# Squares of the later norms on ScalarE, new orders of the steps, and other PSUM banks for the last tile

### What is the reference?

```
x = x + attention(layernorm(x))          # causal, one head of 256, scores of 2048 x 2048
x = x + depool(rmsnorm(layernorm(x)) @ W_in.T + b_in, patches of ctx, patch lengths)
x = x + fp8_gemm(layernorm(x)) + bias    # rows rounded to e4m3, product in f32, result bf16
```

### Which lines change?

Three things. The statistics of the second and third norm of each tile (one `bn_stats` and one `bn_aggr` on VectorE) go: x1 and x2 are written with a row sum (`accum_out`), ScalarE sums (sum - 256 x)^2 over the row, and the factor 1/256^3 is put into the variance; the mean of the third norm is a small operation of GpSimd, for the last tile of VectorE. The last tile's `turn_y` and `h` use S_B[0] and S_B[1] in place of Y_B, its `turn_q` and `ffn` T_B[0] and T_B[1] in place of Q_B, and its ffn result is taken from PSUM by VectorE. And the times, lags, moves and dummy counts are others: the dummies are 253 where they were 220. The lists of moves are left out here.

```diff
-TURNS = [9, 7, 6, 10, 4, 8, 13, 11, 7, 12, 12, 10, 10, 11, 8, 28]
+TURNS = [9, 7, 6, 10, 4, 8, 13, 11, 7, 12, 12, 10, 10, 11, 8, 29]
...
- 'exp': [5.4, 6.0, 9.1, 9.4],
- 'turn_p': [10.5, 13.6, 15.7, 17.0],
- 'pv': [14.9, 17.5, 19, 19.4],
+ 'exp': [5.4, 6.0, 9.2, 9.5],
+ 'turn_p': [10.5, 13.6, 15.7, 17.6],
+ 'pv': [14.9, 17.5, 19, 19.8],
...
- 'ACT': {'S': 0.2,
+ 'ACT': {'attn_out': 2,
+         'x2': 2,
+         'S': 0.2,
...
-FIRST_HOT = 84
+FIRST_HOT = 74
...
- 'turn_w': [0, 0, 0, 45],
+ 'turn_w': [0, 2, 0, 49],
...
- 'turn_x': [15, 8, 5, 0],
- 'proj': [0, 0, 1, 0],
- 'score': [15, 15, 4, 1, 0, 0, 0, 0, 0, 0, 0, 0, 0, 0, 0, 0],
- 'turn_p': [0, 17, 0, 4, 0, 0, 0, 0, 0, 0, 1, 1, 0, 2, 2, 0]}
+ 'turn_x': [19, 8, 5, 0],
+ 'proj': [8, 1, 7, 0],
+ 'score': [12, 31, 0, 0, 0, 0, 0, 4, 0, 0, 0, 2, 2, 0, 0, 0],
+ 'turn_p': [0, 17, 0, 0, 0, 0, 0, 0, 0, 0, 0, 1, 0, 9, 2, 0]}
...
+        def y_bank(a):
+            return S_B[0] if a == TILES - 1 else Y_B
+
+        def h_bank(a):
+            return S_B[1] if a == TILES - 1 else Y_B
+
+        def q_bank(a):
+            return T_B[0] if a == TILES - 1 else Q_B
+
+        def f_bank(a):
+            return T_B[1] if a == TILES - 1 else Q_B
...
+        def row_mean(eng, st):
+            c = norm_cols(st).start
+            eng.wait_ge(x2_ready, st[1] + 1)
+            eng.tensor_scalar(mv[:, c, 0:1], xsum[:, c:c + 1], 1.0 / D, 0.0, ALU.mult, ALU.add).then_inc(mean_ready, 1)
...
+                elif kind in ("attn_out", "x2"):
+                    c = norm_cols(st).start
+                    act.wait_ge(x1_ready if kind == "attn_out" else x2_ready, a + 1)
+                    if var_no[st] >= 1:
+                        act.wait_ge(var_ready, var_no[st])
+                    act.activation(junk[:, :], X[:, ORDER[a], :], ACT.Square, scale=-float(D), bias=xsum[:, c:c + 1],
+                                   accum_out=mv[:, c, 1:2]).then_inc(var_ready, 1)
...
-                    if a >= 1:
+                    if a == TILES - 1:
+                        pe.wait_ge(s_freed, len(s_use))
+                    elif a >= 1:
                         pe.wait_ge(x2_ready, a)
...
-                    if a >= 1:
+                    if a == TILES - 1:
+                        pe.wait_ge(t_freed, len(t_use))
+                    elif a >= 1:
                         pe.wait_ge(f_ready, a)
...
-                                             ALU.mult, ALU.add).then_inc(x1_ready, 1)
-                    dve.wait_ge(x1_ready, a + 1)
-                    row_stats(st, X[:, t, :], norm_cols(st).start)
+                                             ALU.mult, ALU.add,
+                                             accum_out=xsum[:, TILES + a:TILES + a + 1]).then_inc(x1_ready, 1)
...
                 elif kind == "store" and a >= TILES - TAIL:
+                    dve.wait_ge(ffn_done, a + 1)
+                    dve.wait_ge(nan_step, 2 * (a + 1))
+                    dve.tensor_scalar(F1[:, a % 2, :], f_bank(a)[:, 0:D], ss[:, 0:1], nanf[:, a % 2, 1:2],
+                                      ALU.mult, ALU.add).then_inc(f_ready, 1)
                     finish_rows(dve, a)
```

More of the change, by code:

```diff
@@ L46 @@
  'top': 5.7}
[L48 to L52, removed]
+AT_FIRST = {'score': [1], 'top': 2, 'exp': [1.4], 'turn_p': [9.8], 'pv': [15.1], 'attn_out': 17.0}
+HEAD = [-91.7, -69.2, -67.9, -60.9, -55.3, -43.1, -35.8, -53.2, -60.6, -49.9, -47.6, -39.9, -30.9, -26.2,
+ -28.6, -27.7, -26.0, -12.0, -10.2, -12.2, -9.6, -48.4, -48.2, -34.6, -26.6, -40.2, -34.6, -9.0,
+ -3.9, -2.2, 3.0, 8.4, -27.4, -19.3, -17.9, -14.3]
 LAG = {'PE': {'fix': -0.5,
@@ L57 @@
         'pv': 0,
-        'turn_y': -0.5,
+        'turn_y': -0.7,
         'h': -0.3,
         'turn_q': -1.1,
-        'ffn': -1.3},
- 'ACT': {'S': 0.2,
+        'ffn': -1.4},
+ 'ACT': {'attn_out': 2,
+         'x2': 2,
+         'S': 0.2,
          'T': -0.2,
@@ L75 @@
          'top': 0.9,
-         'turn_y': -0.6,
+         'turn_y': -0.7,
          'z': -1.7,
-         'bits': 0,
+         'bits': 0.1,
          'fix': -1.0,
-         'quant_k': -0.4},
+         'quant_k': 0},
  'POOL': {'blend': 2.0,
           'N': -0.5,
-          'xn': 1.0,
-          'square': 1.0,
+          'xn': 0.7,
+          'square': 0.5,
           'bits': -0.8,
-          'store': 0.4,
-          'quant_k': 0.7,
+          'store': 0.6,
+          'quant_k': 1.4,
           'patch': 1.0,
@@ L133 @@
[L133 to L146, removed]
@@ L147 @@
-        [('pv', 14, 0), ('turn_y', 13, 0)], [('turn_p', 14, 2), ('exp', 15, 3)],
-        [('turn_p', 15, 0), ('turn_p', 14, 2)], [('turn_p', 15, 1), ('pv', 14, 2)],
+        [('turn_x', 3, 1), ('turn_x', 3, 0)], [('proj', 3, 0), ('score', 2, 0)],
+        [('turn_p', 1, 0), ('proj', 3, 0)], [('fix', 0, 0), ('top', 2, 0)],
+        [('score', 3, 0), ('weigh', 0, 1)], [('turn_p', 1, 1), ('score', 3, 0)],
+        [('score', 3, 1), ('turn_p', 1, 1)], [('proj', 3, 1), ('score', 3, 1)],
+        [('turn_p', 2, 0), ('weigh', 0, 6)], [('fix', 0, 2), ('fix', 0, 1)],
@@ new lines @@
+        [('fix', 0, 3), ('proj', 3, 3)], [('fix', 0, 4), ('fix', 0, 3)],
+        [('weigh', 0, 8), ('fix', 0, 4)], [('weigh', 0, 11), ('weigh', 0, 10)],
+        [('pv', 2, 0), ('fix', 0, 6)], [('weigh', 0, 12), ('fix', 0, 7)],
+        [('turn_p', 3, 0), ('weigh', 0, 12)], [('turn_p', 3, 1), ('fix', 0, 8)],
+        [('exp', 4, 0), ('score', 4, 0)], [('fix', 0, 12), ('fix', 0, 11)],
+        [('score', 5, 0), ('quant_k', 0, 0)], [('quant_k', 0, 1), ('fix', 0, 13)],
+        [('turn_p', 4, 0), ('proj', 3, 4)], [('pv', 3, 1), ('proj', 3, 5)],
@@ new lines @@
+        [('score', 6, 0), ('attn_out', 3, 0)], [('score', 6, 1), ('score', 6, 0)],
+        [('pv', 4, 0), ('score', 6, 1)], [('patch', 0, 0), ('score', 6, 2)],
+        [('turn_p', 5, 1), ('attn_out', 4, 0)], [('pv', 5, 0), ('exp', 6, 0)],
+        [('turn_p', 5, 2), ('pv', 5, 0)], [('turn_p', 5, 3), ('turn_p', 5, 2)],
+        [('pv', 5, 2), ('pv', 5, 1)], [('turn_p', 6, 0), ('exp', 6, 3)],
+        [('turn_p', 6, 1), ('turn_p', 6, 0)], [('pv', 5, 3), ('turn_p', 6, 1)],
+        [('score', 7, 0), ('attn_out', 5, 0)], [('pv', 6, 0), ('h', 0, 0)],
@@ new lines @@
+        [('turn_p', 6, 2), ('pv', 6, 0)], [('turn_p', 6, 3), ('turn_p', 6, 2)],
+        [('turn_y', 1, 0), ('patch', 2, 0)], [('pv', 6, 1), ('gather', 3, 0)],
+        [('pv', 6, 2), ('h', 1, 0)], [('turn_y', 2, 0), ('z', 0, 0)],
+        [('turn_p', 7, 0), ('h', 2, 0)], [('turn_y', 3, 0), ('gather', 4, 0)],
+        [('score', 8, 2), ('score', 8, 1)], [('turn_q', 1, 0), ('patch', 4, 0)],
+        [('score', 9, 0), ('attn_out', 7, 0)], [('score', 9, 1), ('exp', 8, 2)],
+        [('x2', 4, 0), ('score', 9, 1)], [('h', 4, 0), ('store', 2, 0)],
@@ new lines @@
+        [('turn_p', 8, 1), ('score', 9, 3)], [('exp', 9, 0), ('turn_p', 8, 1)],
+        [('turn_y', 5, 0), ('ffn', 2, 0)], [('pv', 8, 0), ('turn_y', 5, 0)],
+        [('turn_p', 8, 2), ('pv', 8, 0)], [('pv', 8, 1), ('z', 4, 0)],
+        [('turn_p', 9, 0), ('exp', 9, 3)], [('ffn', 3, 0), ('turn_p', 9, 0)],
+        [('h', 5, 0), ('x2', 5, 0)], [('turn_p', 9, 1), ('attn_out', 8, 0)],
+        [('turn_y', 6, 0), ('score', 10, 1)], [('pv', 9, 0), ('gather', 7, 0)],
+        [('turn_p', 9, 2), ('pv', 9, 0)], [('turn_p', 9, 3), ('turn_q', 4, 0)],
@@ new lines @@
+        [('pv', 9, 1), ('store', 4, 0)], [('ffn', 4, 0), ('x2', 6, 0)],
+        [('h', 6, 0), ('ffn', 4, 0)], [('turn_y', 7, 0), ('store', 5, 0)],
+        [('bits', 6, 0), ('score', 11, 1)], [('ffn', 5, 0), ('pv', 10, 0)],
+        [('turn_p', 10, 2), ('ffn', 5, 0)], [('gather', 8, 0), ('turn_p', 10, 2)],
+        [('pv', 10, 1), ('patch', 8, 0)], [('turn_y', 8, 0), ('gather', 9, 0)],
+        [('turn_p', 11, 0), ('bits', 7, 0)], [('ffn', 6, 0), ('turn_p', 11, 0)],
+        [('h', 8, 0), ('x2', 8, 0)], [('turn_p', 11, 1), ('patch', 9, 0)],
@@ new lines @@
+        [('turn_y', 9, 0), ('gather', 10, 0)], [('turn_p', 12, 2), ('pv', 12, 0)],
+        [('ffn', 8, 0), ('h', 10, 0)], [('turn_p', 13, 0), ('attn_out', 12, 0)],
+        [('turn_p', 13, 1), ('turn_p', 13, 0)], [('h', 11, 0), ('x2', 11, 0)],
+        [('score', 14, 0), ('store', 9, 0)], [('score', 14, 2), ('score', 14, 1)],
+        [('pv', 13, 1), ('pv', 13, 0)], [('score', 15, 0), ('turn_q', 10, 0)],
+        [('turn_p', 14, 0), ('exp', 14, 2)], [('score', 15, 3), ('turn_q', 11, 0)],
+        [('turn_p', 14, 1), ('score', 15, 3)], [('ffn', 11, 0), ('patch', 13, 0)],
@@ L153 @@
+ 'ACT': [[('xn', 1, 0), ('xn', 0, 0)], [('xn', 2, 0), ('xstat', 5, 0)],
+         [('split_w', 1, 0), ('split_w', 0, 0)], [('fold_b', 1, 0), ('xstat', 6, 0)],
+         [('fold_w', 0, 0), ('turn_x', 0, 1)], [('keep_b', 0, 0), ('xstat', 7, 0)],
          [('square', 0, 0), ('xstat', 11, 0)], [('square', 0, 1), ('square', 0, 0)],
-         [('square', 0, 3), ('square', 0, 2)], [('square', 0, 4), ('blend', 0, 3)],
-         [('square', 0, 5), ('proj', 1, 1)], [('proj', 0, 4), ('square', 0, 5)],
```

(130 more changed lines are left out.)

50 lines of the change are left out of this document (19 added, 31 removed), and 3 rows, old and new, of the table MOVES.

### Where does the old version spend its time?

One profiled execution on the slowest core, in us unless ns is written; L12 is line 12 of the kernel. 1 busy time (PEld: TensorE's weight loads), 2 busy tenths in 40 slices (PEclk: granted clock), 3 DMA queues, 4 the chain that ended last, 5 costly groups with the idle time before them and its releaser, 6 DMA issues.

```text
span 211.9 us, 4734 instructions
## 1 busy us (share of the span) xinstructions
PE 193.9 (91%) x1475; PEld 173.0 (82%) x1475; DVE 165.9 (78%) x526; ACT 110.4 (52%) x257; POOL 136.4 (64%) x247
## 2 busy tenths in 40 slices
PE   8979997899999999999999999999999999999511
PEld 8967886788888898898978888989889988999400
DVE  2283774688987987739998989967899999987892
ACT  2356699988734221555342755464537435584311
POOL 8375169999401141335869887579878886877752
PEclk9999999999999999999999999999999999999965
DMA  5999800000003320000001100010111100101101
GB/s 142 310 303 385 234 29 2 3 0 0 3 22 100 115 79 0 25 28 25 25 2 54 50 28 25 25 51 26 51 33 46 49 27 28 50 26 41 36 25 50
DMA packets 12002, 13.50 MB, mean 64 GB/s; under 512 B 2208, under 2 KB 9697, under 8 KB 11979
## 3 DMA queue, kind: packets, MB, share of 16 engines
q1 hardware_dynamic: 10058, 10.84, 16.2%
q0 software_dynamic: 832, 2.10, 3.0%
q10 hardware_dynamic: 1088, 0.27, 0.6%
HBM read 9.47 MB, written 3.74 MB: 62 GB/s over the span
## 4 chain that ended last, share of the span: by engine, by line
PE 79%; ACT 8%; DVE 7%; issue 4%; POOL 1%; ACTq 0%; DVEq 0%; POOLq 0%
PE S_B L912 10%; PE S_B L914 9%; PE S_B L913 9%; PE O_B L912 8%; PE O_B L913 7%; PE O_B L914 7%; PE T_B L1015 7%; PE O_B L903 3%; PE Q_B L1062 2%; PE T_B L908 2%; PE Y_B L912 2%; PE Q_B L1089 2%; PE Y_B L1039 2%; PE Y_B L914 2%; PE Y_B L913 2%
## 5 line engine op out<-in xcount | busy, mean ns | idle before, releaser
L912 PE MATMUL O_B<-V,PT_h 128*128 128x258 f32 x136 | 41.1, 302 | 0.0
L913 PE MATMUL O_B<-V,PT_h 128*128 128x258 f32 x136 | 38.6, 284 | 0.0
L914 PE MATMUL O_B<-V,PT_l 128*128 128x258 f32 x136 | 38.3, 281 | 0.0
L841 ACT ACTIVATE PT_h<-T_B 128x512 fp32r<-128x512 f32 (+3 forms) x40 | 21.3, 533 | 28.6 <-PE T_B L1015 28.1
L912 PE MATMUL S_B<-XT_h,GT_h 128*128 128x512 f32 (+3 forms) x80 | 31.0, 388 | 0.0
L859 ACT ACTIVATE SC<-SC,nmax 128x512 f32<-128x512 f32 (+3 forms) x40 | 24.9, 654 | 9.0 <-DVE top L1200 9.0
L914 PE MATMUL S_B<-XT_h,GT_l 128*128 128x512 f32 (+3 forms) x80 | 29.2, 366 | 0.0
L913 PE MATMUL S_B<-XT_l,GT_h 128*128 128x512 f32 (+3 forms) x80 | 29.1, 364 | 0.0
L1168 DVE TENSOR_TENSOR PT_l<-T_B,PT_h 128x512 fp32r<-128x512 f32 (+3 forms) x40 | 24.0, 602 | 6.2 <-ACT PT_h L841 6.0
L1192 DVE TENSOR_SCALAR_CACHE_REDUCE SC<-S_B,row_term 128x512 f32<-128x512 f32 (+3 forms) x40 | 26.4, 667 | 3.0 <-PE S_B L1007 1.5
L642 POOL TENSOR_SCALAR ve<-mv 128x1 f32<-128x1 f32 (+1 forms) x34 | 6.5, 190 | 33.9 <-DVE mv L1100 32.2
(11 more groups left out here) (193 smaller groups left out, 511.8 us busy)
## 6 DMA issues: line engine op xcount, KB each, us to landing
CT<-in_ctx_dram SPq DMA_DIRECT2D x12, 256.0 KB, 10.2
out_dram<-X SPq DMA_DIRECT2D x16, 128.0 KB
X<-in_x_dram SPq DMA_DIRECT2D x3, 512.0 KB, 7.9
patch_table<-CT SPq DMA_DIRECT2D x13, 115.0 KB
X<-in_x_dram SPq DMA_DIRECT2D x4, 128.0 KB, 2.8
SC<-in_L_attn_Wq_dram ACTq DMA_DIRECT2D x1, 256.0 KB, 4.7
SC<-in_L_attn_Wk_dram SPq DMA_DIRECT2D x1, 256.0 KB, 4.8
SC<-in_L_attn_Wv_dram SPq DMA_DIRECT2D x1, 256.0 KB, 5.1
```

The source lines that it names most:

```text
L841: act.activation(PT_h[:, k % PT_SLOTS, 0:w], T_B[n % T_BANKS][:, 0:w], ACT.Copy).then_inc(t_high, 1)
L912: pe.matmul(ps, st_h, mv_h, start=first, stop=False)
L913: pe.matmul(ps, st_h, mv_l, start=False, stop=False)
L914: return pe.matmul(ps, st_l, mv_h, start=False, stop=last)
```

### How long did it take before?

| what | us |
|---|---|
| median of three runs | 214.67 |
| the profiled execution, its own time | 213.69 |
| its span in the profile | 211.9 |
| TensorE busy (matmuls) | 193.9 (91%) |
| VectorE busy | 165.9 (78%) |
| ScalarE busy | 110.4 (52%) |
| GpSimd busy | 136.4 (64%) |
| mean granted TensorE clock | 0.978 of full speed |

### What was predicted before the run?

The prediction took attention to be bound by a fully busy TensorE and the last tile by operations waiting for one another. Attention's 0.3 us and the tail's 1.8 make about 2.1 us less: 212.6 us, range 211.3 to 214.2.

### Faster or slower?

Change in run time: -0.62%.

| | before | changed |
|---|---|---|
| median of 13 runs, us | 214.34 (213.53 to 214.76) | 213.19 (212.21 to 214.11) |
| ratio, 95% interval | | 0.9938 (0.9923 to 0.9954) |
| the profiled execution, its own time | 213.69 | 214.11 |
| its span | 211.9 | 211.9 |

The kernel became 0.6% faster, 1.2 to 1.3 us. The two profiled executions have the same span because one was among the quickest of its kernel and the other the slowest of its own, so their spans must not be subtracted. What can be compared is one stretch of them with another.

The account below looks back on a forecast made before the run.

Parts of the forecast that it names:

- 1.8 in the last tile: Last tile, behind attention, where one operation waits for the next: the tail was to gain 1.8 us.
- The squares buy little in attention, 0.3 us, as TensorE is busy 20.00 of 20 us and has no wait to shrink: Attention: moving 32 statistics off VectorE and giving ScalarE 32 squares can only shrink TensorE's waits; 0.3 us gained in all.
- With its own bank the last tile's transpose starts 1.3 us earlier, and the second norm follows as much earlier: Last tile: with a score bank, the transpose no longer waits for the previous tile's x2 holding the Y bank; minus 1.3 us.
- A T bank takes away 0.3 us: Last tile: the transpose of the quantized rows no longer waits for ScalarE to empty the Q bank; minus about 0.3 us.
- The result on VectorE, minus 0.2: Last tile's last 0.56 us result moves from ScalarE to VectorE, needing little less time and one hand-over fewer; minus 0.2 us.
- The square costs 0.1 to 0.2 more than the statistics: Last tile: 0.45 us square, 0.21 accumulator read and a hand-over replace 0.42 us statistics and an aggregation; plus 0.1 to 0.2.
- VectorE free earlier for the x2 of the tile before, less collision, minus 0.2: Tail: VectorE comes free earlier for the previous tile's x2, so its rounding collides less with the last tile's; minus 0.2 us.
- nothing either way: Start of the kernel: searched orders and dummy counts give no gain or loss, though 33 more dummies could cost some tenths.

### Why the prediction came true in its range and not in its terms

The forecast was 212.6 us (211.3 to 214.2) and faster; 213.19 was measured. The gain was 1.2 us where 2.1 was forecast, 0.3 in attention and 1.8 in the last tile. The sign and the range held, but the largest term, 1.3 us for a bank, came to nothing, and what the gain does rest on, statistics and orders that fit one another, stood in the forecast as 0.3 us and nothing. That the time still fell into a range almost 3 us wide is in good part luck.

**The main cause.** The gain comes from two parts of the change at once, the statistics taken off VectorE and the orders made for it. With the squares moved but the old orders the kernel takes 217.40 us (ratio 1.0148), with the new orders but the statistics left on VectorE 216.06 us (1.0093), and with both and the old banks 212.97 us (0.9936), which is the gain of the full change (0.9938) within the intervals. What either half loses lies in attention: the last tile's x1 begins at 200.28 and 198.95 us with one half and at 196.06 to 196.60 with both, in four profiles. Against the kernel before, where it begins at 196.79, and 196.85 with the new banks alone, that is 0.2 to 0.8 us. The stretch from the first tile's x1 to the last tile's got 0.9 to 1.3 us shorter, but 0.6 us of this lies between the first and the second x1, with the new orders alone too, and stands against a first x1 that comes later. So the traces find about 0.5 of the 1.2 us ahead of the last x1. Where the rest lies is taken up below.

**"The squares buy little in attention, 0.3 us, as TensorE is busy 20.00 of 20 us and has no wait to shrink": the size is near, the reason is wrong.** The squares alone, on the old orders, cost 3.0 us; with orders made for them the last x1 comes about 0.5 us earlier. And a full busy row isn't a rate, since matmuls overlap in the profile. With the same new orders and the same 1052 matmuls from the first to the last x1, TensorE is busy 144.96 us with the statistics on VectorE and 143.56 us with them moved, and idle 2.03 and 0.95 us: more than half of what the stretch lost lies in time that counts as busy. The Trainium skill says the same of a trace, that matmul busy time is a bad metric since matmuls are pipelined (page "Trainium Kernel Development and Optimization", section "Performance Expectations"); this case agrees.

**"With its own bank the last tile's transpose starts 1.3 us earlier, and the second norm follows as much earlier": the first half right, the second wrong.** This is the step that failed. The transpose came 1.2 us sooner after x1. Its copy did not: it stood in ScalarE's order behind the square of the tile before's x2, which the change itself had put there (198.40 to 198.91, then 0.18 for the accumulator), and began 2.31 us after x1, for 2.38 before the change. That an engine's instructions wait in their order even when their own inputs are there is what the Trainium skill says of ScalarE, VectorE and GpSimd, "strict FIFO" queues (page "PSUM — Partial Sum Buffer", section "Engine vs sequencer instructions"); the copy shows it here, as its transposes ended at 197.74. Nor would an earlier copy have helped much. VectorE does z and its greatest value of the tile before ahead of x2, and was busy with them until 201.1 us in the kernel before, where the projection ended at 201.05: two chains of one length. At full clock x2 begins 4.30 us after x1 in the kernel before, 4.34 with the new banks alone, 4.30 in the changed kernel with the clock held, and 4.20 with the copy moved ahead of the square, where the projection had ended 1.1 us before x2. The waiting for the bank had been read as the limit, and what stood ahead of the next two readers wasn't looked at.

**A cause that the prediction didn't have: the clock.** In the changed kernel's profile the granted clock fell from full (2.4 GHz) to half (1.2 GHz) shortly before 200 us, with TensorE busy 0.69 us from 198 to 200, and the projection's matmuls took 0.41 us where they had taken 0.28. This is why x2 came 4.87 us after x1 and not 4.30. In the profile before the clock fell only behind 202 us, when they were done. With 112 dummy matmuls between the steps the clock stayed full, and the kernel took 212.22 us, 1.0 us less. Moving the copy and the projection forward gave 0.6 us (212.58), most of it in the same way, as the projection was over before the clock fell. Over the 13 runs of the changed kernel, the spans are 211.3 to 211.9 us at a mean clock of 0.971 and 210.3 to 210.5 us at 0.982 or 0.983.

**"A T bank takes away 0.3 us": right.** From x2 to the end it is 8.33 us with it and 8.66 without, and 8.35 for 8.72 on the old statistics and orders. The medians of the changed kernel with and without the new banks (213.19 and 212.97 us) don't show it.

**"The result on VectorE, minus 0.2": wrong.** It takes 0.54 us on VectorE, where ScalarE took 0.56, and both start at 208.37; the next addition starts at 209.05, for 209.06 before, so the hand-over that fell away gave nothing.

**"The square costs 0.1 to 0.2 more than the statistics": wrong, it costs nothing there.** From the start of the last x2 to the padded variance it is 1.16 us (201.47 to 202.63), and was 1.20 (201.09 to 202.29). The square takes 0.51 us and its accumulator 0.19, but the read begins 0.41 us after the square, and they replace 0.43 and 0.18 us with a gap between them. The 0.45 us that was forecast for the square was 0.06 too little.

**"VectorE free earlier for the x2 of the tile before, less collision, minus 0.2": wrong.** That x2 begins 1.27 us after the last x1, for 1.31 before. The last z took 0.78 us beside a GpSimd operation before and 0.77 after, where z of the tile before took 0.41.

**The start: "nothing either way": wrong by some tenths.** The first tile's x1 begins at 51.59 to 52.24 us in the five profiles with the new start and at 51.13 to 51.55 in the three with the old one, about 0.5 us later on average, and the changed kernel's profile has TensorE waiting 1.4 us for a weight transfer. That takes back most of the 0.6 us between the first and the second x1. Which of the start's dummies or moves does it wasn't tried.

**What stays open.** Where the rest of the 1.2 us lies. In the profiled executions the kernel with moved statistics, new orders and old banks is 0.4 us faster than that before (213.29 and 213.69), and the medians differ by 1.4; for the new banks alone it is 0.3 and 0.9. The profiled execution of before was 0.65 us under its kernel's median. Most of its other runs have a lower mean clock (0.969 to 0.973, against 0.978) and longer spans (212.2 to 213.0 us). In every profile the clock is full until it falls once to half near the end, so a mean of 0.971 over 212.8 us would put the fall at about 200.5 us, while the projection runs, where the profile has it behind 202 (an estimate from these figures); no profile of such a run was taken. A clock that falls later isn't the whole gain: at a mean of 0.971 the changed kernel's spans are 211.3 to 211.9 us and three of the kernel before 212.8.
